# Scores, top-k and selection reordered within the first phase, with 40 identity transposes at the start

## The diff under test

Five things are changed. TensorE transposes the identity 34 times before the first group of tokens and 6 times before the second. All 8 groups are turned and marked before `compress` of batch 0, and the score row is transposed in the middle of that. VectorE does 15 of the 16 segment rounds ahead of all compressed attention, merges the sorted lists of two neighbouring segments into one (the maximum of one list and the other reversed), and does the final rounds on 256 values. Places, 0/1 matrices, selection matmuls and the projections of the selected tokens are spread between the steps of batch 1. ScalarE evicts the queries and the keys of the selected tokens (VectorE evicted the keys before), and additions to `x_sb` on VectorE and GpSimd are released per batch.

```diff
@@ SyncE
-            sp.wait_ge(topk_step, 2 * (2 * ROUNDS - 1))
+            sp.wait_ge(topk_step, 2 * (2 * ROUNDS - 1) + 1)
@@ GpSimd
-            pool.wait_ge(tok_ps, 4 * B)
...
             for g in BO_GROUPS:
+                pool.wait_ge(tok_ps, 4 + 2 * (g // GPB + 1))
+                settle(pool)
...
@@ ScalarE
             act.wait_ge(w_qk, 16 * 6)
+            act.wait_ge(sg_made, 2)
+            act.activation(gate[:], gate[:], ACT.Exp, scale=-1.0).then_inc(gate_exp, 1)
             for m in range(DC):
                 tok_out(0, m)
             qk_out(0)
-            act.wait_ge(sg_made, 2)
-            act.activation(gate[:], gate[:], ACT.Exp, scale=-1.0).then_inc(gate_exp, 1)
...
             com_turned(5)
+            sel_out(0)
             com_exp(7)
+            sel_out(1)
             com_turned(6)
+            sel_qk_out(0)
             com_turned(7)
...
+            sel_qk_out(1)
@@ TensorE
+            def keep_warm(n):
+
+                for _ in range(n):
+                    pe.transpose(bank[:, 3, 0:P], ident[:], ident[:])
+
+            keep_warm(34)
             turn(0)
+            keep_warm(6)
             turn(1)
...
             marks(3)
+            turn(4)
+            turn(5)
+            marks(4)
+            turn(6)
+            marks(5)
+            turn(7)
+            marks(6)
+            marks(7)
             pe.wait_ge(w_loaded, 16)
             pe.wait_ge(wp_ready, 7)
-            pe.wait_ge(xr_ready, 2 * GPB)
...
             for n in range(2 * RATIO * DC):
                 compress(0, n)
-                if n % GB == GB - 1:
-                    turn(4 + n // GB)
-                    if n >= GB:
-                        marks(3 + n // GB)
-            marks(NG - 1)
+                if n == 3:
+                    pe.wait_ge(sg_made, 2)
+                    pe.wait_ge(xr_ready, 2 * NG)
+                    pe.transpose(bank[0:NB, 0, 0:P], sc_col[:], ident[:]).then_inc(row_ps, 1)
+            pe.wait_ge(row_made, 1)
+            fill(2)
...
             com_values(1)
             com_scores(4)
-            com_scores(5)
-            com_turn(4)
-            com_scores(6)
-            com_out(4)
-            com_turn(5)
-            com_scores(7)
-            com_out(5)
-            com_turn(6)
-
             pe.wait_ge(consts_ready, 2)
             pe.wait_ge(counted, 4)
             pe.matmul(bank[0:NB, 0, 0:2], order_tab[:, 0], count[:, :, P - 1], start=True, stop=True)
             pe.matmul(bank[0:NB, 0, 2:3], order_tab[:, 1], count[:, 0, P - 1:P], start=True, stop=True).then_inc(row_ps, 1)
+            com_scores(5)
+            com_turn(4)
+            com_scores(6)
+            pe.wait_ge(ranked, 8)
+            pe.transpose(bank[:, 1, 0:NB], place_row[:], ident[0:NB, 0:NB]).then_inc(row_ps, 1)
+            com_out(4)
+            com_turn(5)
+            select(0)
+            com_scores(7)
+            com_out(5)
+            select(1)
+            com_turn(6)
+            sel_project(0)
             com_out(6)
             com_turn(7)
-            pe.wait_ge(ranked, 8)
-            pe.transpose(bank[:, 1, 0:NB], place_row[:], ident[0:NB, 0:NB]).then_inc(row_ps, 1)
+            sel_project(1)
             com_out(7)
-            for b in range(B):
-                select(b)
-            for b in range(B):
-                sel_project(b)
-            for b in range(B):
-                com_scores(NCOM + b)
+            sel_values(0)
+            com_scores(NCOM)
+            sel_values(1)
+            com_scores(NCOM + 1)
@@ VectorE
+            def merge():
+
+                dve.wait_ge(seg_moved, 32)
+                lists = final[:].rearrange("b (s two n) -> b s two n", two=2, n=SEL)
+                dve.tensor_tensor(merged[:].rearrange("b (s n) -> b s n", n=SEL), lists[:, :, 0, :], lists[:, :, 1, ::-1], ALU.max).then_inc(topk_step, 1)
+
             def final_round(r):
...
-                dve.max(top8[:], final[:]).then_inc(topk_step, 1)
+                dve.wait_ge(topk_step, 2 * ROUNDS + 2 * r)
+                dve.max(top8[:], merged[:]).then_inc(topk_step, 1)
...
+            rounds(ROUNDS - 1)
             com_values(0)
             com_peak(0)
             com_peak(1)
-            rounds(5)
+            rounds(1)
             com_weight(0)
             com_peak(2)
+            merge()
             rounds(4)
             com_result(0)
             com_weight(1)
             com_peak(3)
-            rounds(4)
+            rounds(6)
             com_result(1)
             com_weight(2)
-            rounds(3)
+            rounds(4)
             com_result(2)
             com_weight(3)
             com_result(3)
-            rounds(8)
+            rounds(2)
+            places()
             com_values(1)
             com_peak(4)
+            ranks()
             com_peak(5)
-            rounds(1)
             com_weight(4)
+            columns()
+            choose(0)
             com_peak(6)
-            rounds(2)
             com_result(4)
             com_weight(5)
+            choose(1)
             com_peak(7)
-            rounds(5)
             com_result(5)
             com_weight(6)
...
+            add_com(0)
             com_result(7)
...
+            sel_values(0)
+            com_peak(NCOM)
+            sel_values(1)
+            com_peak(NCOM + 1)
             dve.wait_ge(com_add, NCOM)
...
+            add_com(1)
```

More of the change, by code:

```diff
@@ L220, in build @@
         final = place("final", [B, SEGS * SEL])
+        merged = place("merged", [B, SEGS * SEL // 2])
         top8 = place("top8", [B, 8])
@@ L355, in build @@
         sel_qk_ps = sem("sel_qk_ps")
-        sel_q = sem("sel_q")
-        sel_k = sem("sel_k")
+        sel_qk = sem("sel_qk")
         com_x = sem("com_x")
@@ L956, in _, with sel_out, sel_qk_out @@
             qk_out(1)
+            def sel_out(b):
+                act.wait_ge(tok_ps, 4 + 2 * (b + 1))
+                act.activation(tokS[:, b], bank[:, b, 0:DC * P].rearrange("p (c n) -> p c n", c=DC), ACT.Copy).then_inc(tok_ready, 1)
+            def sel_qk_out(b):
+                act.wait_ge(sel_qk_ps, b + 1)
+                for i, dst in enumerate((qS, kS)):
+                    for m in range(DC):
+                        act.activation(dst[:, b, m], bank[:, b, (DC * i + m) * P:(DC * i + m + 1) * P], ACT.Identity,
+                                       bias=bqkc_sb[:, i, m:m + 1]).then_inc(sel_qk, 1)
             com_exp(4)
@@ L961, in _ @@
             com_turned(5)
+            sel_out(0)
             com_exp(7)
+            sel_out(1)
             com_turned(6)
+            sel_qk_out(0)
             com_turned(7)
-            for b in range(B):
-                act.wait_ge(tok_ps, 4 + 2 * (b + 1))
-                act.activation(tokS[:, b], bank[:, b, 0:DC * P].rearrange("p (c n) -> p c n", c=DC), ACT.Copy).then_inc(tok_ready, 1)
-            for b in range(B):
-                act.wait_ge(sel_qk_ps, b + 1)
-                for m in range(DC):
-                    act.activation(qS[:, b, m], bank[:, 2 + b, m * P:(m + 1) * P], ACT.Identity, bias=bqkc_sb[:, 0, m:m + 1]).then_inc(sel_q, 1)
+            sel_qk_out(1)
             for b in range(B):
@@ L1365, in com_scores @@
                     b = n - NCOM
-                    pe.wait_ge(sel_q, 2 * (b + 1))
-                    pe.wait_ge(sel_k, 2 * (b + 1))
+                    pe.wait_ge(sel_qk, 4 * (b + 1))
                     qT_of, kT_of = [qS[:, b, c] for c in range(DC)], [kS[:, b, c] for c in range(DC)]
@@ L1411, in sel_project @@
                 pe.wait_ge(tok_ready, 2 * B + b + 1)
-                pe.wait_ge(com_pt, NCOM)
-                pe.wait_ge(com_e, NCOM)
                 for i, w_sb in enumerate((wq_sb, wk_sb)):
@@ L1416, in sel_project, with sel_values @@
                         for c in range(DC):
-                            mm = pe.matmul(bank[:, 2 + 2 * i + b, m * P:(m + 1) * P], w_sb[:, c, m * P:(m + 1) * P], tokS[:, b, c],
+                            mm = pe.matmul(bank[:, b, (DC * i + m) * P:(DC * i + m + 1) * P], w_sb[:, c, m * P:(m + 1) * P], tokS[:, b, c],
                                            start=(c == 0), stop=(c == DC - 1))
                 mm.then_inc(sel_qk_ps, 1)
+            def sel_values(b):
+                pe.wait_ge(sel_qk, 4 * (b + 1))
                 for c in range(DC):
-                    mm = pe.matmul(bank[:, b, DC * P:DC * P + D], tokS[:, b, c], wp_sb[:, 1, c], start=(c == 0), stop=(c == DC - 1))
+                    mm = pe.matmul(bank[:, b, 0:D], tokS[:, b, c], wp_sb[:, 1, c], start=(c == 0), stop=(c == DC - 1))
                 mm.then_inc(com_v_ps, 1)
+            def keep_warm(n):
+                for _ in range(n):
+                    pe.transpose(bank[:, 3, 0:P], ident[:], ident[:])
+            keep_warm(34)
             turn(0)
+            keep_warm(6)
             turn(1)
@@ L1449, in _ @@
             marks(3)
+            turn(4)
[6 more added lines that the diff above has]
+            marks(7)
```

(96 more changed lines are left out.)

## The program it belongs to

```python
blocks = xc.reshape(B, -1, RATIO * H)                      # RATIO = 4
compressed = blocks @ Wc + bc
comp_out = _adjust(_attend(compressed, Wq, bq, Wk, bk, Wv, bv), L)
k_eff = min(SELECT_K, L)                                   # 128
scores = (hidden_states @ Ws + bs)[..., 0]
_, idx = jax.lax.top_k(scores, k_eff)
idx = jnp.sort(idx, axis=-1)
selected = jnp.take_along_axis(hidden_states, idx[..., None], axis=1)
sel_out = _adjust(_attend(selected, Wq, bq, Wk, bk, Wv, bv), L)
...
combined = jnp.concatenate([comp_out * gates[..., 0:1], sel_out * gates[..., 1:2], win_out * gates[..., 2:3]], axis=-1)
out = combined @ Wo + bo
```

## Baseline

| what | value |
|---|---|
| time, median of 3 runs | 1645.19 us (1644.6 to 1646.36) |
| the profiled execution, its own time | 1650.19 us |
| its span | 1648.4 us |
| TensorE matmul busy | 1523.3 us (92%) |
| VectorE busy | 1179.1 us (72%) |
| ScalarE busy | 1006.7 us (61%) |
| GpSimd busy | 704.1 us (43%) |
| mean granted TensorE clock | 0.963 |

### Its profile

How to read it: one execution, slowest core, us unless ns; L and a number is a source line. 1 busy time by engine, 2 the same in 40 slices (tenths; PEclk the granted TensorE clock), 3 DMA queues, 4 the chain that set the end, 5 groups by cost and what they waited for, 6 DMA issues and landing times.

```text
span 1648.4 us, 34911 instructions
## 1 busy us (share of the span) xinstructions
PE 1523.3 (92%) x9908; PEld 1222.0 (74%) x9908; DVE 1179.1 (72%) x3487; ACT 1006.7 (61%) x2558; POOL 704.1 (43%) x781
## 2 busy tenths in 40 slices
PE   7996797499999999997999969999999999799996
PEld 6655686278778778876888857878888777588885
DVE  6195478588888888886565658888888888666665
ACT  3321267477777777783445437777777778455553
POOL 3010344555555555543222235555555554244443
PEclk9898899699999999998999979999999999899998
DMA  5000314300000000002000020000000000000101
GB/s 170 1 1 1 129 41 134 87 4 8 5 5 5 5 5 5 5 7 82 14 7 13 6 67 3 7 5 5 5 5 6 5 5 5 32 26 27 51 25 51
DMA packets 57497, 43.91 MB, mean 27 GB/s; under 512 B 13206, under 2 KB 55378, under 8 KB 57426
## 3 DMA queue, kind: packets, MB, share of 16 engines
q1 hardware_dynamic: 57426, 43.05, 8.6%
HBM read 26.24 MB, written 8.39 MB: 21 GB/s over the span
## 4 chain that ended last, share of the span: by engine, by line
PE 77%; DVE 10%; ACT 4%; issue 4%; POOL 2%; DVEq 1%; ACTq 1%; DMA 0%; POOLq 0%; SPq 0%; PEldq 0%
PE bank L1729 8%; PE bank L1815 8%; PE bank L1783 7%; PE bank L1742 7%; PE bank L1657 6%; PE bank L1658 5%; PE bank L1659 5%; PE bank L1681 4%; PE bank L1880 3%; PE bank L1881 3%; PE bank L1882 3%; PE bank L1541 2%; PE bank L1895 2%; PE bank L1897 2%; PE bank L1896 2%
## 5 line engine op out<-in xcount | busy, mean ns | idle before, releaser
L766 POOL TENSOR_TENSOR rnorm<-sumsq,neg_half 128x8 f32<-128x8 f32 x128 | 210.8, 1647 | 204.5 <-DVE sumsq L2288 204.5
L1157 ACT ACTIVATE prob<-prob,neg_max 128x256 f32<-128x256 f32 x512 | 253.5, 500 | 1.5 <-DVE neg_max L2369 1.5
L780 POOL TENSOR_TENSOR qk_cos<-qk_cos,qk_sin 128x512 f32<-128x512 f32 x128 | 163.4, 1277 | 131.2 <-DVE qk_cos L2251 130.5
L1657 PE MATMUL bank<-wqkv_hi,hT_hi 128*128 128x512 f32 x384 | 177.0, 461 | 3.2 <-DVE hT_lo L2237 2.2
L1659 PE MATMUL bank<-wqkv_hi,hT_lo 128*128 128x512 f32 x384 | 153.8, 400 | 0.0
L1658 PE MATMUL bank<-wqkv_lo,hT_hi 128*128 128x512 f32 x384 | 153.7, 400 | 0.0
L1880 PE MATMUL bank<-h_hi,w_hi 128*128 128x512 f32 (+1 forms) x352 | 143.2, 407 | 10.3 <-POOL h_lo L821 10.3
L1729 PE MATMUL bank<-kT,qT 64*128 64x256 f32 x1024 | 145.2, 402 | 2.0 <-DVE neg_max L2369 2.0
L1289 ACT ACTIVATE act_hi<-act_full 128x512 fp32r<-128x512 f32 x96 | 60.8, 634 | 140.7 <-DVE act_full L2555 140.7
L1188 ACT ACTIVATE pT<-bank 128x512 f32<-128x512 f32 x256 | 144.6, 592 | 1.9 <-PE bank L1815 1.8
L1881 PE MATMUL bank<-h_hi,w_lo 128*128 128x512 f32 (+1 forms) x352 | 140.9, 400 | 0.0
(11 more groups left out here) (265 smaller groups left out, 3769.2 us busy)
## 6 DMA issues: line engine op xcount, KB each, us to landing
x_sb<-in_L_attn_hidden_states SPq DMA_DIRECT2D x8, 512.0 KB, 7.2
x_in<-in_L_attn_hidden_states SPq DMA_DIRECT2D x8, 512.0 KB, 4.9
x_scratch<-x_in SPq DMA_DIRECT2D x8, 512.0 KB, 3.0
f_x<-x_scratch SPq DMA_DIRECT2D x8, 512.0 KB, 4.1
out<-f_y SPq DMA_DIRECT2D x8, 512.0 KB, 3.0
raw<-in_L_ffn_w SPq DMA_DIRECT2D x6, 640.0 KB
hs_attn<-x_sb SPq DMA_DIRECT2D x16, 224.0 KB
hs_ffn<-x_sb SPq DMA_DIRECT2D x64, 56.0 KB, 2.0
```

Of the source, the lines that this page charges most:

```text
L766: pool.tensor_tensor(rnorm[:, part * HEADS:(part + 1) * HEADS], sumsq[:, which * HEADS:(which + 1) * HEADS], neg_half[:, 0:HEADS], ALU.pow ...
L1157: act.activation(prob[:, h], prob[:, h], ACT.Exp, bias=neg_max[:, h:h + 1], scale=-1.0, accum_out=psums[:, h:h + 1]).then_inc(exped, 1)
L1657: pe.matmul(bank[:, to], hT_hi[:, c], wqkv_hi[:, c, cols], start=(c == 0), stop=False)
```

## Measured

New time over old: 0.987, so faster.

The kernel takes 1625.98 us (median of 4 runs, 1623.38 to 1626.5) against 1645.78 us before (4 runs, 1644.6 to 1651.0): 19.8 us less, a ratio of 0.987 (95% interval 0.9847 to 0.9894). The span of the profiled execution is 1624.8 us against 1648.4. The profiled execution of the kernel before (1650.19 us) lay 4.4 us above its median and that of the kernel after (1626.5) 0.5 above, so the difference of the two profiles is 3.9 us more than the 19.8; where the kernel before loses them was not traced.

A forecast was written before the change was run, and what follows sets the result against it. VectorE's serial top-k was taken to set the pace, then nobody. TensorE's marks of group 3 near 33 us, 94 us of work and 3, 5, 7 and 6 us give 148 us, 36 earlier: 1645 less 36 is 1609 us, range 1600 to 1622.

The forecast's parts named there:

- the direction and the mechanism: From about 80 us to the window phase: VectorE's serial top-k sets the pace, then nobody; 0.97 for faster by over 0.2%.
- the selection would fit between batch 1's matmuls: Behind top-k's end near 95 us: the 14.56 us of selection matmuls fit between those of the second batch.
- the window phase and all behind it as unchanged: From the window phase to the end: it starts 36 us earlier and all behind it is unchanged.
- the end of the marks (score and gate matmuls) of token group 3 near 33 us: At the start of the kernel: TensorE finishes marks of group 3 near 33 us.
- its remaining work at the full rate is about 94 us: TensorE, from group 3's marks to the window phase: 94 us of work at full rate, so 127 us.
- the allowance for waits, 21 us: TensorE before the window phase: 3 us evictions in bunched turns, 5 the 15 rounds, 7 half clock after waits, 6 tail.
- taking 36 us from 1645: Whole kernel: the window phase starts 36 us earlier than 184.23 us, so 1645 less 36 is 1609 us.
- 5 us for the identity turns: At the start: identity turns end the half-rate start sooner, where eight transposes take 1.97 us against 1.04 later; 5 us.
- the merge as a gain: VectorE's 16 final rounds: merging halves their columns, about 0.7 us less in each, 11 us of VectorE time.
- The milestones: Before the window phase: score row about 47 us, 15 segment rounds done by about 72 us, top-k's end near 95 us.

## Afterwards

### Why the prediction was wrong, and what was right

**The main cause of the 20 us.** Top-k's rounds on VectorE were moved into time in which VectorE had nothing to do. Before, they began at 83.5 us, interleaved with batch 0's attention, and ended at 141.5; after, 15 run from 61.5 us on while TensorE still compresses and projects batch 0, and the last ends at 111.6, before batch 1 asks for the counts at 121.7. Between the first projection of batch 1 and the window phase TensorE's idle time falls from 22.0 to 2.4 us and its busy time from 52.9 to 48.9 at a granted clock of 1.00 instead of 0.86. With the rounds alone put back the kernel took 1640.25 us instead of 1625.98, and TensorE waited 10.49 us for the counts. Of the 23.7 us gained in that part, the early rounds are 12.3 by that run, and the selection spread between batch 1's steps is 4.0 by a run with the selection alone put back to the end. That same run, set beside the kernel before, gives the tail behind the selection: from the last selection matmul to the window phase 10.74 us instead of 17.04, 6.3 us less. Before, six additions on GpSimd ran from 167.4 to 183.2 us, to the end of the phase, and VectorE's products of 128x1 beside them took 2.1 us instead of 0.16; in the changed kernel, released per batch, they end at 155.3 us. What in the changed tail did it was not separated, and about 1 us of the 23.7 is left over. Each of these parts is read from one execution of each kernel. Ahead of batch 1 nothing is gained: the reordering loses 7.3 us there, and the identity turns (the 40 transposes of the identity at the start) bring 7.0.

**Right: the direction and the mechanism.** The prediction said that a serial chain of VectorE rounds leaves TensorE idle and at a low clock from 120 us on, and that the selection would fit between batch 1's matmuls. Both are seen, though spreading the selection, a block of 14.56 us before, was worth only 4.0 us. It gave the window phase and all behind it as unchanged, and it is (1464.0 us against 1464.2). It put the end of the marks (score and gate matmuls) of token group 3 near 33 us; it was 32.2.

**Wrong, and the largest error: "its remaining work at the full rate is about 94 us".** The step behind it was to add up, from the end of group 3's marks to the window phase, what TensorE still has to do. From 32.2 us to the window phase at 160.8 it is 128.6 us. Of these some 12 us are lost at the half clock and 3.5 us idle, so the work is about 113 us, 19 us more than I counted. The prediction does not give the parts of its 94; by my own working, the compression of the two batches is most of the error: it is 64 matmul instructions of 0.43 us in the trace, 27.5 us, and I counted 32. A step of `compress` is one call in the program but two matmul instructions in the profile (four calls are the "x8" of 3.43 us), and I gave each call the time of one instruction: 13.7 us short. The marks of four groups, 1.68 us each at the full rate, were counted as two: 3.3 us short. The other 2 us are not accounted for.

**Wrong: the allowance for waits, 21 us (3 for evictions, 5 for the 15 rounds, 7 at the half clock, 6 of tail).** It came to about 15.6: 3.5 idle and 12 at the half clock. The mechanism of the half clock was not the one forecast: it did not follow waits, the clock fell among the bunched marks while TensorE was busy. The wait for the rounds did not appear, because TensorE was late itself. 94 and 21 behind 33 us give the 148 us that I forecast, 113 and 15.6 behind 32.2 give the 160.8 that were measured.

**Wrong: taking 36 us from 1645.** The forecast set the new start of the window phase, 148 us, against 184.23 us, which is a time of the profiled execution (1650.19 us), and took the difference from the median of 1645. On the scale of the profiled execution the same forecast is 1614 us. Of the 17 us by which 1609 was too low, about 13 come from the start of the window phase and 4 from this.

**Wrong in size: 5 us for the identity turns.** Without them the kernel took 1633.02 us, 7.0 us more. But they are not sure: put into the kernel before they brought 2.9 us in the median, a ratio of 0.9979 whose interval reaches 1.0, and in half of the profiled executions the clock was lost again before 20 us, and then they were worth about 2 us.

**Wrong: the merge as a gain.** Two sorted lists are merged into one, which halves the values of the 16 final rounds. I counted 11 us of VectorE time for it. It was 8.3 us (a round takes 0.96 us instead of 1.48), and without the merge the kernel took 1626.08 us, the same.

**The milestones were all late.** The score row was expected at 47 us, the 15 rounds' end at 72, top-k's end near 95; they came at 58.9, 83.9 and 111.6. The 12 us at the score row are about what the half clock took up to there: the marks of groups 4 to 7 took 13.04 us, twice their time at the full rate, their turns 7.8 us, nearly twice, and the four steps of `compress` ahead of the row 5.72 us instead of 3.43.

**Where the half clock's cost went.** Bunching the turns and marks cost TensorE some 12 us at half rate between 30 and 57 us. With them spread between matmuls of 512 columns the granted clock was 1.00 between 40 and 60 us, and yet the kernel took 1628.54 us: TensorE then waited 8.03 us for VectorE's 15 rounds. In the changed kernel two limits end at nearly the same time, TensorE reaches the first transposes of attention weights at 87.9 us, and the first exponents, which ScalarE makes behind VectorE's rounds, are there at 86.6, so little can be won by removing one limit alone. For TensorE's half clock the run above shows it. For VectorE's rounds there is only a hint: with the rounds put back behind the first peaks batch 1 began at 114.52 us, and in the run with the selection last, which kept the early rounds and lost the clock at its start too, at 114.87.

### What to carry to other kernels

Look for the engine that a serial chain runs on and for the stretch in which that engine waits for the first input of something else: moving the chain there was worth 12.3 us, while making its steps shorter (the merge) was worth nothing, because the chain already ended before it was needed. A difference taken from one profiled execution belongs to that execution: here it was 3.9 us more than the difference of the medians. When summing the remaining work of an engine, take the profile's own counts, not the program's calls: a call in fp32 was two instructions here, and that error alone was 13.7 us. Before pursuing lost time such as a half clock, see which other engine arrives at the same meeting point, and how much later.

### What was not expected of the hardware

**The clock falls while TensorE is busy.** In the changed kernel the granted clock was 0.50 between 30 and 40 us and 0.57 between 40 and 60, where TensorE was busy 9.59 of 10 and 20.00 of 20 us; these are half, 1.2 GHz, for most of the time. What it did before and meanwhile were marks (matmuls of 4 columns) and transposes; it came back to 1.00 during matmuls of 512 columns (8 of them took 5.72 us, against 3.43 later). With the same turns and marks between such matmuls it was 0.83 between 30 and 40 us and 1.00 from there to 60. The Trainium skill ("TensorE: Matmul & The Clock Gate", Part 1: The HAM clock gate) says that "the default state is throttled, and activity releases the throttle", and gives two levels, half and full. The trace agrees with the levels (1.09 and 1.95 us for the same eight transposes); it adds that being busy in the profile does not mean being at the full level, for the clock was 0.57 where TensorE was busy for all of 20 us.

**The first half-rate stretch does not show in the granted clock.** In the kernel before, the clock reads 1.00 between 10 and 30 us, and yet eight transposes take 1.97 us at 13.11 us and 1.04 at 44.35. Only the durations tell of it.

**Whether the identity turns hold the clock differs from one execution to the next.** With identical instructions up to there it was 1.00 between 10 and 20 us in three profiled executions and 0.74 or 0.75 in three. The Trainium skill ("TensorE: Matmul & The Clock Gate", Part 1: The HAM clock gate) says of the start that "it's run-variable"; the profiles here agree, three against three. How much of the spread of the times comes from it is not shown: the kernel before with these turns ran from 1638.23 to 1649.22 us, and without them from 1641.89 to 1650.93. What decides it was not tried.
